# First tile rotated out of PSUM before its norm, norm weights spread by a matmul, compact rope tables, reordered queues

## Chip, cores and metric

One core of one Trainium2 chip runs the whole program. The metric is the device time of one execution in microseconds (us). The kernel before has a median of 270.34 us over 3 runs.

## What is computed

A transformer block with adaptive layer norm on x of shape (4, 512, 256), all in fp32. Six modulation rows per batch come from a small product; the attention half has 16 heads of 16 and a window of 128 keys; the second half is a mixture of 8 experts of rank 64, one per token.

```python
mod = silu(c) @ wmod                       # sa, ca, ga, sb, cb, gb; |ga|, |gb| kept at 0.25 or more
h = layernorm(x) * (1 + ca) + sa
q, k, v = split(h @ Wqkv)                  # 256 columns each
q = q * rsqrt(mean(q * q) + 1e-6) * q_norm_w      # k likewise, over all 256 columns
q, k = rope(q), rope(k)                    # x1*cos - x2*sin, x2*cos + x1*sin in each head of 16
probs = softmax(q @ k.T / 4 where 0 <= qi - ki <= 127)
x = x + ga * ((probs @ v) @ Wo)
h = layernorm(x) * (1 + cb) + sb
e = argmax(h @ Wg.T)
x = x + gb * 4 * prob[e] * (h @ A[e].T @ Bw[e].T)
```

## The kernel before

The 2048 tokens are 16 tiles of 128, four per batch; tile t is named in brackets, as score_group(t, n). The five queues (SyncE for DMAs, TensorE, ScalarE, VectorE, GpSimd) are written out by hand, each in its own order, with semaphores between them; each engine works strictly along its list. From tile 4 to tile 11 the lists are loops over s that overlap about four tiles; before and after that, every call is written out. The TensorE loop starts with score_group(4, 1) at line 535.

One tile goes like this. VectorE takes mean and variance of x (x_stats, x_mean), GpSimd raises variance plus epsilon to -0.5 (x_variance, x_deviation), VectorE normalises (x_normed). TensorE transposes (x_T), ScalarE modulates on the way out of PSUM (hidden, into hT). TensorE projects: queries_keys gives 512 columns in bank 6, values 256 columns. ScalarE squares and sums queries and keys (squares), GpSimd takes the inverse root (mean_squares, inverse_rms), ScalarE copies qk out of PSUM with that scale (queries_keys, L688). GpSimd multiplies it by the tables cosw (straight, L1434) and sinw (crossed, L1444), which hold norm weight times cosine or sine; VectorE adds the two (rotated, L977). TensorE transposes that (rotated_T), ScalarE writes queries_T and keys_T, TensorE makes the scores in two groups of eight heads (score_group, L346). VectorE merges the two key tiles under the mask (merge, L988), takes the maximum (L994), subtracts it (L1000); TensorE transposes (scores_T), ScalarE takes the exponential (exps, L723), GpSimd masks (previous, own). TensorE multiplies by the values (heads), turns back (heads_back), VectorE normalises (normalised), TensorE projects (heads_T, project_heads), VectorE adds the residual (residual, L1019), and the expert half follows (x1_T, up, chosen, hidden_T, project_down, result).

Details that matter here. Tile 0 is rotated by straight(0) on GpSimd and crossed_first on VectorE (L971), both from the normalised copy qk. rope_table(j) on VectorE (L1095, L1098) makes the tables for the j-th tile of a batch, six instructions each, from trig_s (sine and cosine for queries with the factor 1/4, and for keys without it) and normw. normw is filled by a DMA that reads the 2 KB of norm weights once per partition (L248). gate_rows and gate_values (L938 to L944) make ga and gb, which go out to DRAM and come back spread over the partitions (L259, L261); fold_first on GpSimd (L1463, L1464) multiplies Wo and the expert weights by them, and project_heads(0) waits for it. keep_busy(n, bank) (L436) issues n matmuls of ones whose result nobody reads, two instructions each; ahead of the loop there are 41 of these matmuls.

## Time and profile before

| | us |
|---|---|
| median of 3 runs | 270.34 |
| lowest, highest | 268.73, 271.82 |
| the profiled execution, its whole time | 270.25 |
| the profiled execution, span from first to last instruction | 268.5 |

The span is what the rows count in; 1.75 us lie around it. PE is TensorE's matmuls, DVE is VectorE, ACT ScalarE, POOL GpSimd, SP SyncE. A timeline row gives the start, the time to the end of its last instruction, engine, line, operation, the tiles written and read, the number of instructions merged into the row, and in brackets how long the engine had nothing to do before it and who released it. Matmuls overlap in the pipeline, so the durations of neighbouring rows overlap a little; the distance of two starts is what the first one costs.

### The profile page before, as it was taken

How to read it: one execution, taken by the hardware profiler on the slowest of the kernel's cores; microseconds unless marked ns; L12 is line 12 of the kernel's file. 1: busy time of each engine (PE TensorE's matmuls, PEld its weight loads, DVE VectorE, ACT ScalarE, POOL GpSimd, SP SyncE). 2: the span in 40 equal slices, each digit the busy share in tenths (PEclk: the TensorE clock that was granted, in tenths of full speed). 3: DMA queues.
4: the chain of work that ended last, by engine and by line, in shares of the span. 5: the costliest groups of instructions: out<-in, count | busy, mean ns of one | idle time of the engine just before them, and what ended most of it. 6: DMA issues, size and time to landing. Idle time of an engine off the chain costs nothing. (4 is left out here: it accounts for less than half of the span.)

```text
span 268.5 us, 8390 instructions
## 1 busy us (share of the span) xinstructions
PE 255.7 (95%) x3002; PEld 195.7 (73%) x3002; DVE 214.7 (80%) x439; ACT 143.8 (54%) x394; POOL 169.9 (63%) x298
## 2 busy tenths in 40 slices
PE   7989888999999999999999999999999999997995
PEld 6777565778777777878777777778787777775783
DVE  4478889998988897978889888979898979787432
ACT  2344744555556656565665665564655664633321
POOL 3053999969685567787794668676974576634210
PEclk9999999999999999999999999999999999999999
DMA  6995000000000000000000000000000000000000
GB/s 208 338 361 174 4 2 2 2 0 22 0 22 5 22 0 23 2 20 4 4 22 0 22 4 21 4 22 0 22 4 20 2 22 5 0 23 2 20 22 20
DMA packets 7256, 9.87 MB, mean 37 GB/s; under 512 B 672, under 2 KB 5936, under 8 KB 7088
## 3 DMA queue, kind: packets, MB, share of 16 engines
q1 hardware_dynamic: 6928, 8.94, 10.1%
q8 instruction: 25, 0.41, 0.7%
q10 hardware_dynamic: 288, 0.39, 0.4%
q14 instruction: 15, 0.12, 0.2%
HBM read 7.23 MB, written 2.11 MB: 35 GB/s over the span
## 5 line engine op out<-in xcount | busy, mean ns | idle before, releaser
L1457 POOL TENSOR_SCALAR_AFFINE_SELECT own_p<-expT 128x512 f32<-128x512 f32 x64 | 41.8, 662 | 19.4 <-ACT expT L723 19.4
L723 ACT ACTIVATE expT<-ps 128x512 f32<-128x512 f32 x64 | 37.0, 596 | 24.3 <-PE ps L273 23.5
L1451 POOL TENSOR_SCALAR_AFFINE_SELECT prev_p<-expT 128x512 f32<-128x512 f32 x48 | 32.0, 675 | 26.1 <-ACT expT L723 26.0
L278 PE MATMUL ps<-wqkv_s,hT 128*128 128x512 f32 (+1 forms) x128 | 47.2, 492 | 0.0
L1000 DVE TENSOR_TENSOR shifted<-ps,negm 128x512 f32<-128x512 f32 x64 | 43.1, 684 | 0.4
L273 PE MATMUL ps<-ident,shifted 128*128 128x128 f32 x256 | 39.1, 277 | 2.4 <-DVE x L1019 1.2
L994 DVE TENSOR_REDUCE negm<-ps 128x8 f32<-128x1024 f32 x32 | 39.1, 1222 | 2.5 <-issue 0.4
L273 PEld LDWEIGHTS ps<-ident,shifted 128*128 128x128 f32 x256 | 29.2, 141 | 9.9 <-issue 5.6
L278 PE MATMUL ps<-up_s,h2T 128*128 128x256 f32 (+2 forms) x132 | 35.9, 396 | 0.1
L988 DVE COPY_PREDICATED ps<-take_prev,ps 128x1024 f32<-128x1024 uint8 x24 | 29.4, 1225 | 8.1 <-PE ps L346 8.0
L428 PE MATMUL ps<-down_g,hmT 128*128 128x256 f32 x128 | 30.5, 381 | 0.2 <-ACT hmT L759 0.2
L428 PEld LDWEIGHTS ps<-down_g,hmT 128*128 128x128 f32 x128 | 23.8, 190 | 8.1 <-issue 5.3
L278 PEld LDWEIGHTS ps<-wqkv_s,hT 128*128 128x128 f32 x128 | 22.2, 192 | 10.1 <-issue 9.1
L346 PE MATMUL ps<-kT,qT 32*64 32x192 f32 (+4 forms) x960 | 27.8, 319 | 0.6 <-ACT kT L708 0.6
L278 PEld LDWEIGHTS ps<-up_s,h2T 128*128 128x128 f32 x132 | 22.3, 189 | 7.5 <-issue 2.9
L368 PE MATMUL ps<-own_p,v_s 128*17 128x128 f32 x512 | 24.9, 273 | 0.0
L1444 POOL TENSOR_TENSOR t<-qk,sinw 128x256 f32<-128x256 f32 x30 | 22.3, 764 | 1.1 <-ACT qk L688 1.1
L346 PEld LDWEIGHTS ps<-kT,qT 32*64 32x64 f32 (+1 forms) x960 | 17.7, 134 | 6.3 <-issue 5.3
L665 ACT ACTIVATE h2T<-ps,mod_s 128x128 f32<-128x128 f32 x32 | 12.9, 454 | 15.9 <-PE ps L273 15.9
L1434 POOL TENSOR_TENSOR t<-qk,cosw 128x512 f32<-128x512 f32 x16 | 20.7, 1291 | 0.9 <-ACT qk L688 0.7
L367 PE MATMUL ps<-prev_p,v_s 128*17 128x128 f32 x384 | 20.8, 275 | 0.4 <-issue 0.3
L1400 POOL TENSOR_TENSOR rs<-ve,pow_s 128x1 f32<-128x1 f32 x32 | 17.7, 552 | 4.6 <-POOL ve L1397 0.4
(90 smaller groups left out, 446.8 us busy)
## 6 DMA issues: line engine op xcount, KB each, us to landing
out<-obuf SPq DMA_DIRECT2D x16, 128.0 KB, 1.7
xs<-x SPq DMA_DIRECT2D x3, 512.0 KB, 9.2
wmod_s<-wmod SPq DMA_DIRECT2D x1, 1024.0 KB, 9.8
gates<-gate_rows SPq DMA_DIRECT2D x1, 1024.0 KB, 4.8
up_s<-up_t SPq DMA_DIRECT2D x1, 528.0 KB, 9.0
wqkv_s<-wqkv SPq DMA_DIRECT2D x1, 512.0 KB, 5.2
down_s<-down SPq DMA_DIRECT2D x1, 512.0 KB, 9.9
xs<-x SPq DMA_DIRECT2D x1, 384.0 KB, 7.8
```

Of the source, the lines that this page charges most:

```text
L273: last = pe.transpose(dst[:, i * P:(i + 1) * P], src, ident[:, :])
L278: last = pe.matmul(dst, lhs_t(k), rhs(k), start=(k == 0), stop=(k == parts - 1))
L346: last = pe.matmul(dst, qT[rows, t % 2, n, queries], flat[:, keys], start=True, stop=True)
L368: last = pe.matmul(dst, v_s[:, t % JT, h, :], own_p[:, c, i, :], start=(t % JT == 0), stop=True)
L428: last = pe.matmul(ps[:, B_DN, 0:D], hmT[:, t % 2, k, :], down_g[:, (t // JT) % 2, k, :], start=(k == 0), stop=(k == EC - 1))
L723: act.activation(expT[:, c, :, :].rearrange("p h q -> p (h q)"), ps[:, B_T[c], :], ACT.Exp).then_inc(a_exp[c], 1)
L988: dve.copy_predicated(own, pick, other).then_inc(v_pick[n], 1)
L994: dve.tensor_reduce(negm[:, n, :, :], own, AX.X, ALU.max, negate=True).then_inc(v_max[n], 1)
L1000: dve.tensor_tensor(shifted[:, t % 2, c, :, :], own[:, :, cc, :], negm[:, n, :, cc].unsqueeze(2).to_broadcast([P, CH, P]), ALU.add).then_i ...
L1444: pool.tensor_tensor(dst[:, :, a, :], src[:, :, 1 - a, :], sin[:, :, a, :], ALU.mult).then_inc(g_t2, 1)
L1451: pool.affine_select(out=prev_p[:, c, :, :], in_=expT[:, c, :, :], compare_op=ALU.is_ge, fill=0.0, base=-1, pattern=[[0, CH], [-1, P]], ch ...
L1457: pool.affine_select(out=own_p[:, c, :, :], in_=expT[:, c, :, :], compare_op=ALU.is_ge, fill=0.0, base=0, pattern=[[0, CH], [1, P]], chann ...
```

## The change

- The norm weights arrive as one row of 2 KB in one partition (nrow). TensorE multiplies a column of ones by that row into bank 1, ScalarE copies the result to normw. The DMA that spread them is gone. The new DMA stands second in SyncE's queue; the one for trig moves ahead of the query and key weights. On ScalarE's queue the two first DMAs change places.
- trig_s holds cosine, minus sine and sine once, 8 numbers each. The factor 1/4 of the queries moves to queries_T. rope_table(j) takes three instructions of twice the length instead of six.
- Tile 0: TensorE projects queries (bank 6) and keys (bank 2) separately. After ScalarE's squares of each half, VectorE multiplies that half straight out of PSUM by cosw and sinw (turned_first), adds the two products (added_first), and multiplies by the inverse root last (rotated_first). straight(0), crossed_first, and ScalarE's queries_keys(0) are gone.
- rope_table(2) and (0) stand ahead of x_stats(1) on VectorE; gate_values stands behind the first two subtractions of tile 0 instead of ahead of merge(0, 0).
- qT has four buffers instead of two.
- Of the 41 keep_busy matmuls ahead of the loop 20 remain, 9 of them behind the first projection. The norm matmul is new. gate_rows moves from ahead of x_T(1) to behind the projections of tile 1; queries_keys(1) goes ahead of score_group(0, 0); values(2) goes behind heads(0, 1).
- The written-out orders of all queues for tiles 0 to 3 and from 12 on are others (calls change places with neighbours); the loops stay, but for the renamed semaphore (a_qk is now qk_out) and counts that fit tile 0's missing increments.

```diff
-        trig_s = sb("trig_s", [P, JT, 2, 2, HD])
+
+        trig_s = sb("trig_s", [P, JT, 3, HALF])
+        nrow = sb("nrow", [1, 2 * D])
         normw = sb("normw", [P, 2, D])
...
-        qT = sb("qT", [P, 2, GROUPS, P])
+        qT = sb("qT", [P, QDEEP, GROUPS, P])
         kT = sb("kT", [P, PAIR, GROUPS, JT, P])
...
+        first_qk = [ps[:, B_QK, 0:D], ps[:, KEYS_BANK, 0:D]]
...
             sp.dma_start(c_s[:, :, :], c_t).then_inc(ld_c, 16)
+            sp.dma_start(nrow[:, :], norms.unsqueeze(0)).then_inc(ld_norm, 16)
             sp.dma_start(wmod_s[:, 1, 0:2 * D], mod_t[:, 1, 0:2 * D]).then_inc(ld_mod, 16)
+            sp.dma_start(trig_s[:, :, :, :], trig).then_inc(ld_trig, 16)
             sp.dma_start(wqkv_s[:, :, 0:2 * D], w_t[:, :, 0:2 * D]).then_inc(ld_wqk, 16)
-            sp.dma_start(trig_s[:, :, :, :, :], trig).then_inc(ld_trig, 16)
-            sp.dma_start(normw[:, :, :].rearrange("p i d -> p (i d)"), norms.partition_broadcast(P)).then_inc(ld_trig, 16)
             sp.dma_start(wqkv_s[:, :, 2 * D:3 * D], w_t[:, :, 2 * D:3 * D]).then_inc(ld_wv, 16)
             sp.dma_start(xs[:, 0, 1:JT, :], x_t[1:JT].rearrange("j p d -> p j d")).then_inc(ld_x[1], 16)
...
                 bank_free(pe, after)
-                project(ps[:, B_QK, :], lambda k: hT[:, t % 2, k, :], lambda k: wqkv_s[:, k, 0:2 * D], DC, p_qk)
+                if t == 0:
+                    for i in range(2):
+                        project(first_qk[i], lambda k: hT[:, 0, k, :], lambda k: wqkv_s[:, k, i * D:(i + 1) * D], DC, (p_first, p_qk)[i])
+                else:
+                    project(ps[:, B_QK, :], lambda k: hT[:, t % 2, k, :], lambda k: wqkv_s[:, k, 0:2 * D], DC, p_qk)
 
...
             pe.wait_ge(c_const, 1)
             keep_busy(WARM, 3)
+            pe.wait_ge(ld_norm, 16)
+            pe.matmul(ps[:, NORM_BANK, :], ones_f[0:1, :], nrow[:, :], start=True, stop=True).then_inc(p_norm, 1)
             pe.wait_ge(c_ident, 1)
             pe.wait_ge(c_zero, 1)
-            modulation_rows(0, 7)
-            modulation_T(0, 7, (m_shift_s[0], 0))
+            modulation_rows(0, 0)
+            modulation_T(0, 6)
             x_T(0)
+            keep_busy(3, 3)
+            queries_keys(0, (m_cols_s[0], 0))
+            values(0, (a_hT, 0))
             keep_busy(5, 3)
-            queries_keys(0)
-            values(0, (a_hT, 0))
-            keep_busy(12, 3)
-            gate_rows(1)
             x_T(1, (a_v, 0))
-            keep_busy(2, 3)
+            keep_busy(4, 3)
             rotated_T(0)
-            keep_busy(6, 3)
-            score_group(0, 0, (m_rows_s, 0))
-            queries_keys(1, (a_qk, 0))
-            modulation_rows(1, 7, (m_cols_s[0], 0))
+            queries_keys(1, (qk_out, 0))
+            score_group(0, 0, (m_shift_s[0], 0))
             values(1, (a_hT, 1))
-            keep_busy(3, 5, (a_k, 0), (a_q, 0))
+            modulation_rows(1, 7)
+            gate_rows(4, (a_v, 1))
+            x_T(2, (m_rows_s, 0))
+            scores_T(0, 0, (qk_out, 1))
             score_group(0, 1)
-            x_T(2, (a_v, 1))
-            keep_busy(3, 5)
-            scores_T(0, 0, (a_qk, 1))
-            keep_busy(2, 5)
-            modulation_T(1, 4, (a_hT, 2))
             scores_T(0, 1, (a_k, 0), (a_q, 0))
             queries_keys(2, (a_exp[0], 0))
-            scores_T(0, 2, (m_cols_s[1], 0))
             rotated_T(1, (a_exp[1], 0))
+            scores_T(0, 2, (a_hT, 2))
             scores_T(0, 3, (m_shift_s[1], 0))
             score_group(1, 0)
-            values(2, (a_exp[2], 0))
             heads(0, 0, (a_exp[3], 0))
             heads(0, 1)
+            values(2, (a_exp[2], 0))
             heads_back(0, (a_oT, 0))
             x_T(3, (a_v, 2))
-            scores_T(1, 0, (a_qk, 2))
+            scores_T(1, 1, (a_k, 1), (a_q, 1))
+            modulation_T(1, 6, (qk_out, 2))
             score_group(1, 1)
-            scores_T(1, 1, (a_k, 1), (a_q, 1))
+            scores_T(1, 0, (m_cols_s[1], 0))
+            rotated_T(2, (a_exp[1], 1))
+            heads_T(0, (a_hT, 3))
             queries_keys(3, (a_exp[0], 1))
-            heads_T(0, (a_hT, 3))
-            rotated_T(2, (a_exp[1], 1))
             project_heads(0, (a_onT, 0))
...
 
+            def squares_first(i):
+
+                act.wait_ge((p_first, p_qk)[i], 1)
+                act.activation(sq[:, i, :], first_qk[i], ACT.Square, scale=D ** -0.5, accum_out=ssq[:, 0, i:i + 1]).then_inc(a_sq, 1)
...
-                act.activation(qT[:, t % 2, :, :].rearrange("p n k -> p (n k)"), ps[:, B_KQ, 0:D], ACT.Identity).then_inc(a_q, 1)
+                act.activation(qT[:, t % QDEEP, :, :].rearrange("p n k -> p (n k)"), ps[:, B_KQ, 0:D], ACT.Identity,
+                               scale=HD ** -0.5).then_inc(a_q, 1)
 
             def exps(t, c):
...
+            act.dma_start(wmod_s[:, 0, 0:2 * D], wmod[0:P, 0:2 * D]).then_inc(ld_mod, 16)
             act.dma_start(xs[:, 0, 0, :], x_t[0]).then_inc(ld_x[0], 16)
-            act.dma_start(wmod_s[:, 0, 0:2 * D], wmod[0:P, 0:2 * D]).then_inc(ld_mod, 16)
             act.wait_ge(ld_c, 16)
             act.activation(ec[:, :, :], c_s[:, :, :], ACT.Exp, scale=-1.0).then_inc(m_exp, 1)
-            modulation_rows(0, 7)
-            modulation(0, 7)
+            act.wait_ge(p_norm, 1)
+            act.activation(normw[:, :, :].rearrange("p i d -> p (i d)"), ps[:, NORM_BANK, :], ACT.Identity).then_inc(a_norm, 1)
+            modulation_rows(0, 0)
+            modulation(0, 6)
             hidden(0)
-            squares(0)
+            squares_first(0)
+            squares_first(1)
             values(0)
-            queries_keys(0)
-            gate_rows(1)
             hidden(1)
+            keys_T(0)
             queries_T(0)
-            keys_T(0)
             squares(1)
             values(1)
+            queries_keys(1)
             modulation_rows(1, 7)
...
-            def crossed_first():
-                dve.wait_ge(c_rope[0], 6)
-                done(dve, a_qk, 0)
-                dst, src, sin = [a.rearrange("p i (h a d) -> p (i h) a d", h=NH, a=2)
-                                 for a in (t2[:, 0, :, :], qk[:, 0, :, :], sinw[:, 0, :, :])]
+            def turned_first(i):
+
+                dve.wait_ge(c_rope[0], 3)
+                dve.wait_ge(a_sq, i + 1)
+                dve.tensor_tensor(t1[:, 0, i, :], first_qk[i], cosw[:, 0, i, :], ALU.mult).then_inc(v_first, 1)
+                dst, src, sin = [a.rearrange("p (h a d) -> p h a d", h=NH, a=2) for a in (t2[:, 0, i, :], first_qk[i], sinw[:, 0, i, :])]
                 for a in range(2):
-                    dve.tensor_tensor(dst[:, :, a, :], src[:, :, 1 - a, :], sin[:, :, a, :], ALU.mult).then_inc(g_t2, 1)
+                    last = dve.tensor_tensor(dst[:, :, a, :], src[:, :, 1 - a, :], sin[:, :, a, :], ALU.mult)
+                    last.then_inc((qk_out if i == 0 and a else v_first), 1)
+
+            def added_first():
+                dve.wait_ge(v_first, 5)
+                dve.wait_ge(qk_out, 1)
+                dve.tensor_tensor(t1[:, 0, :, :], t1[:, 0, :, :], t2[:, 0, :, :], ALU.add).then_inc(v_first, 1)
+
+            def rotated_first():
+
+                dve.wait_ge(v_first, 6)
+                dve.wait_ge(g_rqk, 1)
+                for i in range(2):
+                    last = dve.tensor_scalar(rr[:, 0, i, :], t1[:, 0, i, :], rqk[:, 0, i:i + 1], None, ALU.mult)
+                last.then_inc(v_rr, 1)
...
                 done(dve, p_kq, t - 2)
-                done(dve, g_t1, t)
-                done(dve, g_t2, t, 2)
+                done(dve, g_t1, t - 1)
+                done(dve, g_t2, t - 1, 2)
                 dve.tensor_tensor(rr[:, t % 2, :, :], t1[:, t % 2, :, :], t2[:, t % 2, :, :], ALU.add).then_inc(v_rr, 1)
...
 
-                dve.wait_ge(ld_trig, 32)
-                for i in range(2):
-                    w = normw[:, i, :].rearrange("p (h d) -> p h d", h=NH)
-                    dve.tensor_tensor(cosw[:, j, i, :].rearrange("p (h d) -> p h d", h=NH), w,
-                                      trig_s[:, j, i, 0, :].unsqueeze(1).to_broadcast([P, NH, HD]), ALU.mult).then_inc(c_rope[j], 1)
-                    for a in range(2):
-                        dve.tensor_tensor(
-                            sinw[:, j, i, :].rearrange("p (h a d) -> p h a d", h=NH, a=2)[:, :, a, :],
-                            w[:, :, HALF * (1 - a):HALF * (2 - a)],
-                            trig_s[:, j, i, 1, HALF * a:HALF * (a + 1)].unsqueeze(1).to_broadcast([P, NH, HALF]),
-                            ALU.mult).then_inc(c_rope[j], 1)
+                dve.wait_ge(ld_trig, 16)
+                dve.wait_ge(a_norm, 1)
+                w, sin = [a.rearrange("p i (h a d) -> p (i h) a d", h=NH, a=2) for a in (normw[:, :, :], sinw[:, j, :, :])]
+                every = [P, 2 * NH, HALF]
+                dve.tensor_tensor(cosw[:, j, :, :].rearrange("p i (n d) -> p (i n) d", d=HALF),
+                                  normw[:, :, :].rearrange("p i (n d) -> p (i n) d", d=HALF),
+                                  trig_s[:, j, 0, :].unsqueeze(1).to_broadcast([P, 4 * NH, HALF]), ALU.mult).then_inc(c_rope[j], 1)
+                for a in range(2):
+                    dve.tensor_tensor(sin[:, :, a, :], w[:, :, 1 - a, :], trig_s[:, j, 1 + a, :].unsqueeze(1).to_broadcast(every),
+                                      ALU.mult).then_inc(c_rope[j], 1)
...
             x_mean(0)
             x_normed(0)
+            rope_table(2)
             rope_table(0)
             x_stats(1)
             x_mean(1)
+            turned_first(0)
+            turned_first(1)
+            x_normed(1)
+            added_first()
+            rotated_first()
             x_stats(2)
+            x_stats(3)
             x_mean(2)
-            x_stats(3)
-            crossed_first()
-            x_normed(1)
-            rotated(0)
+            rope_table(1)
             x_mean(3)
-            gate_values()
-            rope_table(1)
+            x_normed(2)
             merge(0, 0)
             maximum(0, 0)
+            subtract(0, 0)
             subtract(0, 1)
-            subtract(0, 0)
-            x_normed(2)
+            gate_values()
+            merge(0, 1)
+            rotated(1)
+            maximum(0, 1)
+            subtract(0, 2)
+            subtract(0, 3)
+            x_normed(3)
             x_stats(4)
-            merge(0, 1)
-            maximum(0, 1)
+            x_stats(5)
             x_mean(4)
-            subtract(0, 2)
-            rotated(1)
-            subtract(0, 3)
-            x_stats(5)
-            x_stats(6)
-            rope_table(2)
             merge(1, 0)
-            x_normed(3)
             maximum(1, 0)
+            subtract(1, 1)
+            denominators(0)
...
             x_variance(0)
             x_deviation(0)
+            x_variance(1)
             fills()
             mean_squares(0)
+            x_deviation(1)
             inverse_rms(0)
-            x_variance(1)
-            x_deviation(1)
-            straight(0)
             x_variance(2)
             x_deviation(2)
             mean_squares(1)
             inverse_rms(1)
+            x_variance(3)
             crossed(1)
             straight(1)
+            x_deviation(3)
+            mean_squares(2)
+            own(0, 0)
+            previous(0, 1)
             own(0, 1)
-            own(0, 0)
...
-    return np.ascontiguousarray(np.stack([k * np.float32(HD ** -0.5), k], 1))
+    return np.ascontiguousarray(np.stack([cos, -sin, sin], 1))
 
 
...
```

## Rows read from the trace of the kernel before

**Rows 1.** The page: busy time of the engines, share of the span, instructions

```profile
PE 255.7 (95%) x3002; PEld 195.7 (73%) x3002; DVE 214.7 (80%) x439; ACT 143.8 (54%) x394; POOL 169.9 (63%) x298
```

**Rows 2.** Busy time by stretch: stretch, length, busy (instructions) per engine, clock, DMA, GB/s

```profile
30.00:35.00 5.00, 4.03 (x47) 2.69 (x48) 4.56 (x12) 3.57 (x11) 4.71 (x9) 1.00 0.01 3
...
60.00:75.00 15.00, 15.00 (x201) 11.66 (x199) 13.11 (x26) 8.56 (x24) 12.22 (x21) 1.00 0.04 11
...
210.00:225.00 15.00, 15.00 (x190) 11.13 (x183) 12.52 (x26) 8.83 (x26) 10.39 (x18) 1.00 0.04 11
225.00:240.00 15.00, 14.38 (x225) 11.17 (x224) 12.76 (x24) 7.00 (x16) 6.75 (x11) 1.00 0.04 11
240.00:255.00 15.00, 12.99 (x152) 9.60 (x137) 9.08 (x23) 5.74 (x15) 5.60 (x10) 1.00 0.03 10
```

**Rows 3.** Timeline of TensorE, from the start to the scores of tile 0

```profile
1.16 3.78 PE L436 MATMUL ps<-ones_f 128*128 128x128 f32 x16 [1.16 <-POOL ones_f L1480]
5.57 1.10 PE L285 MATMUL ps<-wmod_s,silu 128*32 128x128 f32 x16 [0.63 <-DMA wmod_s<-wmod]
...
7.84 2.34 PE L436 MATMUL ps<-ones_f 128*128 128x128 f32 x10
9.97 3.07 PE L278 MATMUL ps<-wqkv_s,hT 128*128 128x512 f32 x8
12.88 2.84 PE L436 MATMUL ps<-ones_f 128*128 128x128 f32 x24
...
17.30 0.44 PE L273 MATMUL ps<-ident,xn 128*128 128x128 f32 x2 [0.99 <-DVE xn L963]
...
19.89 0.73 PE L346 MATMUL ps<-kT,qT 32*128 32x128 f32 x16
```

**Rows 4.** Timeline of TensorE, later: projection 2, heads_back(0), project_heads(0), x1_T(0), loop start

```profile
27.89 1.91 PE L278 MATMUL ps<-wqkv_s,hT 128*128 128x512 f32 x4
...
36.54 0.63 PE L273 MATMUL ps<-ident,oT 128*128 128x128 f32 x4 [0.87 <-ACT oT L729]
...
42.05 1.10 PE L278 MATMUL ps<-wo_g,onT 128*128 128x256 f32 x4
...
47.34 0.44 PE L273 MATMUL ps<-ident,xn 128*128 128x128 f32 x2 [0.63 <-DVE xn L1035]
...
82.18 0.69 PE L346 MATMUL ps<-kT,qT 32*64 32x64 f32 x32
```

**Rows 5.** TensorE from 10.5 to 80 us: the keep_busy matmuls, count, busy, mean ns

```profile
L436 PE MATMUL ps<-ones_f 128*128 128x128 f32 x56 | 7.2, 275 | 0.0
```

**Rows 6.** Timeline of VectorE: a table, tile 0's rotation, its first merge

```profile
9.54 0.42 DVE L1095 TENSOR_TENSOR cosw<-normw,trig_s 128x256 f32<-128x256 f32 x1 [3.45 <-DMA normw<-norms]
9.89 0.48 DVE L1098 TENSOR_TENSOR sinw<-normw,trig_s 128x128 f32<-128x128 f32 x2
...
11.43 0.43 DVE L952 BATCH_NORM_STATS2 st<-xs 128x6 f32<-128x256 f32 x1 [0.32 <-DMA xs<-x]
...
15.09 1.83 DVE L971 TENSOR_TENSOR t<-qk,sinw 128x256 f32<-128x256 f32 x2 [2.07 <-ACT qk L688]
...
17.17 0.68 DVE L977 TENSOR_TENSOR rr<-t 128x512 f32<-128x512 f32 x1
...
20.79 1.23 DVE L988 COPY_PREDICATED ps<-take_prev,neg_s 128x1024 f32<-128x1024 uint8 x1 [0.47 <-PE ps L346]
...
40.15 0.42 DVE L1013 TENSOR_TENSOR on<-ps,rden 128x256 f32<-128x256 f32 x1
```

**Rows 7.** Timeline of ScalarE: the modulated tile 0

```profile
8.15 0.81 ACT L665 ACTIVATE hT<-ps,mod_s 128x128 f32<-128x128 f32 x2
```

**Rows 8.** Timeline of GpSimd: inverse root, tile 1's rotation, a fold

```profile
13.41 0.71 POOL L1400 TENSOR_TENSOR rqk<-ssqe,pow_s 128x2 f32<-128x2 f32 x1
...
25.65 2.49 POOL L1444 TENSOR_TENSOR t<-qk,sinw 128x256 f32<-128x256 f32 x2 [1.13 <-ACT qk L688]
28.09 1.28 POOL L1434 TENSOR_TENSOR t<-qk,cosw 128x512 f32<-128x512 f32 x1
...
36.99 0.72 POOL L1463 TENSOR_TENSOR wo_g<-wo_s,gates 128x256 f32<-128x256 f32 x1
```

**Rows 9.** Timeline of SyncE: the gate rows going out and coming back

```profile
18.86 1.32 SPq L259 DMA_DIRECT2D gate_rows<-grow  x4
22.41 0.35 SPq L261 DMA_DIRECT2D gates<-gate_rows  x1
```

**Rows 10.** DMA issues: KB and median us to landing

```profile
gates<-gate_rows SPq DMA_DIRECT2D x1, 1024.0 KB, 4.8
...
normw<-norms SPq DMA_DIRECT2D x1, 256.0 KB, 6.8
...
trig_s<-trig SPq DMA_DIRECT2D x1, 128.0 KB, 4.9
```

314 lines of the change are left out of this document (157 added, 157 removed).

## Prediction, made before the changed kernel ran

> **What bounds the kernel now.** Read the page's busy shares first [rows 1]: TensorE 95%, VectorE 80%. Then busy time by stretch [rows 2]: from 60 us on TensorE is busy 15.00 of 15 us while VectorE has 12.5 to 13.1. Only the tail (14.38 and 12.99 of 15) and the first 50 us (4.03 of 5 from 30 to 35) have gaps. So in the middle TensorE's own work is the time, and every microsecond by which it enters the loop earlier is one off the end, as long as no other engine falls behind.
>
> Next the timeline of TensorE from the start [rows 3, 4]. The first projection starts at 9.97, the loop at 82.18: 72.2 us. In these lie 7.2 us of keep_busy matmuls [rows 5], 56 instructions for 28 matmuls, and bracketed gaps of 4.2 us in seven places, 0.99, 0.87 and 0.63 among the longest. What remains is work that must be done: 72.2 - 7.2 - 4.2 = 60.8 us. The fillers stand where TensorE has nothing ready, so they are waiting in other clothes: the head is bound by the latency of tile 0 through all engines. Its timeline on VectorE [rows 6] shows the parts: rotation ends at 17.85, first merge at 20.79.
>
> **The head, step by step.** I carry every start forward from the rows, in each queue's new order.
>
> Start. The norm matmul has 512 columns, two instructions. The level of the clock matters: the granted clock column says 1.00 (2.4 GHz) in every stretch [rows 2], yet the 10 filler instructions at 7.84 took 2.34 us and the 24 at 12.88 took 2.84, 0.234 against 0.118 each [rows 3]. So before about 10 us matmuls run at half rate. The first query-key instruction took the same 512 columns; its group of four costs 1.9 warm [rows 4], so two cost 0.95 warm, 1.8 at half rate. The warm-up fillers end near 4.8, the norm matmul then near 6.5, so modulation_rows(0) starts at 6.5 instead of 5.57 and hT, which ended at 8.96 [rows 7], comes near 9.8. Before, 5 fillers held TensorE till 9.97 although hT was there at 8.96. Now 3 of them end near 10.1. The first projection starts at 9.95, as before: the norm matmul (cost 0.9) eats what two fillers fewer give. The query and key weights are issued one place later; a queue step is about 0.5 us, and they have slack.
>
> Tables. normw landed at 9.5 (issued 2.69, 6.8 us [rows 10]). Now it is copied near 7.2, and trig lands near 7.1. A table was 4 half-pieces and two 0.42 us instructions, 1.5 us [rows 6]; with three longer ones I take 1.4. Two tables run from 7.3 to 10.2, in time for x_stats(1), which waits for its DMA (11.43 before [rows 6], some 0.7 earlier now that the 256 KB are gone).
>
> Rotation of tile 0. Queries are projected at 11.1, their squares and sum end at 11.7. turned_first(0) reads PSUM: one 256-wide product at 0.42, as the normalisation at 40.15, and two 128-wide at 0.2 apart as in the table: 0.8 us [rows 6]. It ends at 12.6, turned_first(1) (squares at 12.7) at 13.6. x_normed(1) follows to 14.05, added_first 0.68 to 14.7, rotated_first twice 0.4 to 15.4. The inverse root (0.71 [rows 8]) is done on GpSimd by 14.3, hidden under these. Before, the rotation ended at 17.85, so it is 2.4 us earlier. The two crossed products took 1.83 us, 0.9 each, while GpSimd multiplied; the new ones run while GpSimd does only one-column work. The far bound for turned_first is that 0.9 an instruction, 2.7 us a half: rotation then at 18.8, 1 us later than before; I take the nearer row since one operand is in PSUM.
> That GpSimd and VectorE disturb each other is in the Trainium skill, SBUF — State Buffer, section Who interferes with whom: a VectorE instruction with two SBUF inputs contends with a GpSimd one that reads SBUF, one with a single SBUF input does not. By that rule turned_first is safe even beside GpSimd, and the 2.7 us bound falls away; the 1.83 us row agrees.
>
> Scores of tile 0. rotated_T(0) at 15.5, queries and keys copied by 17.3; queries_keys(1) fills TensorE from 16.1 to 18.05, scores(0, 0) end at 18.8 (20.6 before), values(1), modulation and gate rows till 20.9. x_T(2) waits for ScalarE's gate copy: a new gap of 0.75. merge, maximum and subtract on VectorE (1.25, 1.25, 0.65) bring the first scores_T to 22.1 (26.46 before, behind fillers).
>
> Tile 1's rotation on GpSimd can start when qk(1) is copied, 21.2 (25.65 before), and takes 2.49 + 1.28 [rows 8] to 24.9. rotated_T(1) at 26.1; two gaps near 0.5 and 0.9 here. The last scores_T of tile 0 ends at 28.8, scores(1, 0) at 29.9, heads(0) at 30.95, values(2) under out_T's wait, heads_back(0) at 32.0 against 36.54 [rows 4]. gate_values, moved behind two subtractions, ends at 23.5 (18.84 before). From grow to landed gates it took 22.41 - 18.86 + 4.8 = 8.35 us [rows 9, 10], so they land at 31.9. GpSimd is free for fold_first at 33.0, 4.6 us for six products [rows 8], done at 37.6. project_heads(0) starts at 38.0, against 42.05: 4.05 earlier. The cover is 1.1 us: gates later than 33.0 delay all behind them one for one. SyncE's first output stands far behind.
>
> VectorE then: residual(0) at 39.1, merge(2, 0) to 41.3, x1_normed to 41.75; x1_T(0) at 41.9 against 47.34 [rows 4]. It gains another 1.4 since rope_table(3) (1.5 us) goes behind it. scores(2, 1) waits for subtract(2, 0) (0.25), scores_T(2, 0) for chosen(0) (0.35); queries_keys(4) starts at 49.7 against 54.95. From there rows show TensorE without gaps up to 82.18, so the walk gives the loop at 76.9, 5.3 earlier.
>
> Second way, by work: 9.95 + 60.8 + 0.2 (tile 0's projection in halves) + 9 fillers at 0.237 = 2.1 + gaps of the walk, 0.75 + 0.5 + 0.9 + 0.2 + 0.25 + 0.35 and small ones = 3.1, gives 76.1. I take 76.8, near the walk, which includes the drains: **5.4 us** from the head.
>
> Four qT buffers, the factor in queries_T and the renamed waits cost nothing: ScalarE is busy 8.6 to 9 of 15 us [rows 2] and no TensorE gap waits for qT.
>
> **The tail.** Its gaps between 225 and 255 are 0.62 + 2.01 = 2.6 us [rows 2]. The orders from 12 on swap neighbours: scores(14, 0) and (14, 1) go earlier, one_hot(13) ahead of merge(15, 1). No work is removed. Bounds: all but 1.6 of the gaps stays (gain 1.0), or a swap adds a gap of 0.7. I take a gain of 0.3.
>
> **Sum.** 270.25 (profiled execution, 268.5 span and 1.75 around it) - 5.4 - 0.3 = 264.55. The median before is 270.34, 0.1 above that execution: **264.6 us**.
>
> **Rivals.**
> 1. The gates come late. For: their chain now starts 4.7 us later and has 1.1 us cover. Against: six queue steps that are all measured. If they land at 35 rather than 31.9, 2 us of the head are lost: 266.6.
> 2. VectorE is the bound of the head. For: 4.56 of 5 us from 30 to 35 [rows 2], and nearly every wait of my walk is for it. Then only the 2.4 us of the rotation and the tail's 0.3 come through: 267.6. Against: fillers and gaps before, 11.4 us, were in part for GpSimd and the first DMAs, and two tables now run in VectorE's idle 3.45 us [rows 6].
> 3. The slower side: TensorE runs at half rate for longer. 41 fillers become 20, and 21 of them covered the waits for tile 0. If matmuls stayed at the 0.234 level [rows 3] from 10 to 25 us, the 11 us of real work there cost up to 11 more: 270.3 - 5.7 + 11 = 275.6. It decides from 5.7 us of work at the low level on. Against: the walk has no gap over 0.9 us, and TensorE had one of 0.99 at 17.3 and kept 0.118 after it.
> The Trainium skill, TensorE: Matmul & The Clock Gate, Part 1, section What's actually happening, says that throttled is the default and activity releases it. It speaks against fewer fillers; the trace agrees in that the rate was the low one at first and doubled while matmuls ran.
> 4. Nothing of the rotation helps since x_stats(1) waits for its DMA to 11.4: costs 0.5, inside the range.
>
> **Chances and range.** Forecast 0.64, rival 1 0.13, rival 2 0.14, rival 3 0.05, a tail slip that eats most 0.04. A measurement of this kernel tells about 1% (2.7 us) from nothing. Faster by over 1% (below 267.6): the forecast, rival 1, a third of rival 2: 0.81; within 1%: 0.13; slower: 0.06. Range: down to 262.3 (clock up one stage earlier 0.9, tail gain 0.7 more, walk short by 0.7), up to 267.6 at rival 2.
>
> **What would show it.** In the profile after: first projection at 9.7 to 10.2, tile 0's rotation ending at 15.4, turned_first's three instructions 0.8 us together, project_heads(0) near 38.0, x1_T(0) near 41.9, the loop's first scores at 76.8, and TensorE still at 15 of 15 in the middle. A rotation as late as 17, fold_first waiting for the gates, or matmuls of 0.234 us past 11 us would make it wrong.

## The result and the profile after

| | before | changed |
|---|---|---|
| median of 18 runs each, us | 268.64 | 267.1 |
| lowest, highest | 268.36, 271.82 | 266.48, 271.31 |
| profiled execution: time, span | 270.25, 268.5 | 266.54, 264.8 |

The ratio is 0.9926, with a 95% interval of 0.9906 to 0.9947: 2.0 us or 0.74% less. That is inside the 1% band that was called "within 1%", where the forecast was 264.6 and over 1% faster. The ratio leaves out the five executions of the changed kernel at 270.93 to 271.31 us, whose mean granted clock was 0.993 or 0.994; the medians count them.

The page after, against [rows 1]:

```profile
PE 250.8 (95%) x2966; PEld 190.2 (72%) x2966; DVE 216.0 (82%) x433; ACT 143.3 (54%) x393; POOL 168.7 (64%) x297
```

Busy time by stretch, against [rows 2] (length, busy and instructions of TensorE, weight load, VectorE, ScalarE, GpSimd; clock, DMA, GB/s):

```profile
60.00:75.00 15.00, 14.79 (x202) 11.39 (x195) 12.66 (x28) 8.91 (x26) 10.75 (x18) 1.00 0.04 11
...
210.00:225.00 15.00, 13.96 (x181) 9.90 (x179) 13.51 (x22) 7.32 (x21) 9.10 (x16) 1.00 0.04 12
225.00:240.00 15.00, 13.34 (x185) 10.24 (x186) 12.30 (x23) 6.39 (x16) 6.72 (x12) 1.00 0.03 10
```

The middle is TensorE's, as before. But from 210 to 240 TensorE now idles 2.7 us where [rows 2] shows 0.6. Some of that is the whole kernel standing 4 to 5 us further on at the same time of the span, so a better measure is from the loop's start to the end of the span: 268.5 - 82.18 = 186.3 us before and 264.8 - 77.07 = 187.7 after. The tail got longer.

Timeline of TensorE after, start and head, against [rows 3, 4] (start, us, engine, line, operation, tiles, count, idle before and what ended it):

```profile
4.69 1.12 PE L456 MATMUL ps<-nrow,ones_f 1*128 1x512 f32 x2
5.74 0.67 PE L296 MATMUL ps<-wmod_s,silu 128*32 128x128 f32 x16
...
8.60 2.83 PE L289 MATMUL ps<-wqkv_s,hT 128*128 128x256 f32 x12 [0.55 <-issue]
...
15.93 0.73 PE L361 MATMUL ps<-kT,qT 32*128 32x128 f32 x16
...
20.23 0.41 PE L284 MATMUL ps<-ident,xn 128*128 128x128 f32 x2 [1.27 <-ACT graw L672]
...
24.84 0.66 PE L284 MATMUL ps<-ident,rr 128*128 128x128 f32 x4 [0.63 <-DVE rr L1013]
26.70 1.26 PE L284 MATMUL ps<-ident,shifted 128*128 128x128 f32 x8 [1.21 <-DVE shifted L1036]
...
37.75 1.03 PE L289 MATMUL ps<-wo_g,onT 128*128 128x256 f32 x4
...
41.98 0.38 PE L284 MATMUL ps<-ident,xn 128*128 128x128 f32 x2
...
77.07 0.69 PE L361 MATMUL ps<-kT,qT 32*64 32x64 f32 x32
```

Loop start 77.07 looks like the forecast 76.8, project_heads(0) at 37.75 like 38.0 and x1_T(0) at 41.98 like 41.9. It is a coincidence of two errors. In this execution the 16 modulation instructions took 0.67 us and the first projection began at 8.60; in [rows 3] they took 1.10 and it began at 9.97. TensorE had its high rate ahead of the first projection, which therefore began 1.4 us earlier than the forecast's starting point, and the rest of the head was slower than forecast by 1.6. Which of the two belongs to the change is what the first experiments settle.

### The profile page after: what moved, and what is told of

Read it like the earlier page. It is cut to its first block, busy times and chain, and to the rows that moved or that the text cites. A ratio compares the mean times of both kernels' runs of the same rounds, so it can differ in the third digit from the quotient of the medians.

```text
span 264.8 us, 8310 instructions
## 1 busy us (share of the span) xinstructions
PE 250.8 (95%) x2966; PEld 190.2 (72%) x2966; DVE 216.0 (82%) x433; ACT 143.3 (54%) x393; POOL 168.7 (64%) x297
## 4 chain that ended last, share of the span: by engine, by line
PE 80%; DVE 11%; issue 4%; ACT 2%; POOL 1%; DVEq 0%; ACTq 0%; POOLq 0%
PE ps L289 29%; PE ps L284 22%; PE ps L443 10%; PE ps L361 8%; PE ps L383 4%; PE ps L382 4%; DVE ps L1024 2%; DVE negm L1030 2%; PE ps L451 2%; DVE shifted L1036 1%; ACT expT L742 1%; POOL ve L1434 1%; ACT h2T L678 1%; DVE on L1049 0%; DVE gtmp L963 0%
## 5 line engine op out<-in xcount | busy, mean ns | idle before, releaser
L289 PE MATMUL ps<-wqkv_s,hT 128*128 128x256 f32 (+1 forms) x132 | 47.1, 481 | 0.9 <-issue 0.5
L289 PEld LDWEIGHTS ps<-wqkv_s,hT 128*128 128x128 f32 x132 | 22.9, 190 | 10.5 <-issue 8.9
L1483 POOL TENSOR_TENSOR t<-qk,sinw 128x256 f32<-128x256 f32 x30 | 21.1, 725 | 0.9 <-ACT qk L706 0.9
L1434 POOL TENSOR_TENSOR ve<-mv,eps_ln 128x1 f32<-128x1 f32 x32 | 7.1, 223 | 22.4 <-DVE mv L1066 12.9
```

The source lines that it names most:

```text
L289: last = pe.matmul(dst, lhs_t(k), rhs(k), start=(k == 0), stop=(k == parts - 1))
```

## Experiments

Four of them separate head and tail, and tell how far one kernel's executions differ. "Head" is everything ahead of the TensorE loop, "tail" the written-out orders from tile 12 on.

**1. The kernel before, again.** No edit.

> The kernel before, once more, unchanged. Its profiled execution was 270.25 us, yet 18 runs of it have a median of 268.64, 1.6 below. Theory A (TensorE's clock): in that execution the matmuls ran at the low level until 10 us; in the usual execution they reach the high one earlier, so the same kernel enters the loop near 80.6 instead of 82.18 and ends near 266.9 (span). Theory B (the gap is later, in the middle or the tail): the loop starts at 82.2 again and the difference lies behind it. Ratio 1.00.

Measured: median 268.74, ratio 0.9986 (0.996 to 1.0012). Its profiled execution spans 266.6 where the one of before spans 268.5, with the same code. Timeline of its TensorE:

```profile
5.32 0.67 PE L285 MATMUL ps<-wmod_s,silu 128*32 128x128 f32 x16 [0.45 <-DMA wmod_s<-wmod]
...
8.26 2.82 PE L278 MATMUL ps<-wqkv_s,hT 128*128 128x512 f32 x8
...
80.22 0.69 PE L346 MATMUL ps<-kT,qT 32*64 32x64 f32 x32
```

In [rows 3] the 10 filler instructions at 7.84 still took 0.234 each, and the projection at 9.97 took 3.07 instead of 2.82. So TensorE reaches its high rate at about 5 us or only after 10 us, from one execution of the same kernel to the next. They are called early and late below. That moves the loop's start by 82.18 - 80.22 = 2.0 us and the end by 1.9. 7 of these 12 runs lie at 268.35 to 268.83 and 5 at 269.69 to 270.2.

**2. The changed kernel, again.** No edit.

> The changed kernel again, beside the others. Ratio 0.9926 as measured (-2.0 us); loop entered at 77.1. Of its 18 runs five took 271 us with a mean granted clock of 0.993 against 1.000 in the rest. Theory A (fewer fillers let the clock fall for a while in some executions): such executions appear here too and not, or less often, for the kernel before. Theory B (chance, the same for both): as often in both.

Measured: median 268.39, ratio 0.9928 (0.9897 to 0.9959). This execution got the late rise. Timeline of its TensorE:

```profile
4.88 2.07 PE L456 MATMUL ps<-nrow,ones_f 1*128 1x512 f32 x2
6.88 1.10 PE L296 MATMUL ps<-wmod_s,silu 128*32 128x128 f32 x16
...
10.39 2.87 PE L289 MATMUL ps<-wqkv_s,hT 128*128 128x256 f32 x12
...
78.88 0.69 PE L361 MATMUL ps<-kT,qT 32*64 32x64 f32 x32
```

Now like can be set beside like:

| us | early: before, changed | late: before, changed |
|---|---|---|
| first projection | 8.26, 8.60 | 9.97, 10.39 |
| loop start | 80.22, 77.07 | 82.18, 78.88 |
| first projection to loop | 71.96, 68.47 | 72.21, 68.49 |
| loop start to end of span | 186.4, 187.7 | 186.3, 187.7 |
| span | 266.6, 264.8 | 268.5, 266.6 |

The head gives 3.15 to 3.3, the tail takes 1.3 to 1.4 back, and 1.8 to 1.9 is left, near the 2.0 of the ratio.

**3. The changed head with the old orders from tile 12 on.**

```diff
             score_group(12, 1)
+            scores_T(12, 1, (v_hm, 10), (a_lsum, 10))
...
+            scores_T(13, 2, (v_x1, 12))
+            x1_T(12, (a_k, 14), (a_q, 14))
             score_group(14, 0)
...
```

> The changed kernel, but behind the loops (from score_group(12, 1) on) every queue has the order of the kernel before. Theory A (the new tail order loses what the head won: 1.4 us between the two profiles): loop entered at 77.1 as in the changed kernel, end 1.3 to 1.4 us earlier than it, span 263.4, 265.1 us, ratio to before 0.987. Theory B (the tail loses since it is reached with the other engines in a different state, whatever the order): ratio as for the changed kernel, 0.9926.

Measured: ratio 0.9885 (0.9844 to 0.9927), 3.1 us, from 6 executions; loop start to end 265.5 - 78.98 = 186.5.

**4. The old head with the new orders from tile 12 on.** The opposite exchange.

> The kernel before with the changed kernel's order behind the loops only. Theory A: 1.3 to 1.4 us slower than before, ratio 1.005. Theory B: no difference, 1.000. My prediction said a gain of 0.3 us from these orders, 0.999.

Measured: ratio 1.0043 (1.0015 to 1.0071), 1.2 us slower; loop start to end 267.9 - 80.41 = 187.5. Who TensorE waits for from 190 us on, changed tail on the old head (total us, times, longest):

```profile
...
PE ps L273 <- DVE on L1013: 0.9, 2, 0.7
PE ps L278 <- ACT onT L734: 0.4, 2, 0.2
...
PE ps L278 <- ACT h2T L665: 0.3, 1, 0.3
```

and with both as before (experiment 1):

```profile
PE ps L273 <- DVE hm L1079: 1.3, 2, 1.1
...
PE ps L273 <- DVE on L1013: 0.2, 1, 0.2
```

All waits together are 3.8 us with the new orders and 2.8 with the old ones. The new ones put 0.7 on the wait for on, 0.2 on onT and 0.3 on h2T, and take 0.3 off that for x. The longest gap stands in both, ahead of the same transposition of scores. Timeline of TensorE, with the new orders and with the old ones:

```profile
242.33 0.63 PE L273 MATMUL ps<-ident,shifted 128*128 128x128 f32 x4 [0.99 <-issue]
```

```profile
241.11 0.63 PE L273 MATMUL ps<-ident,shifted 128*128 128x128 f32 x4 [1.11 <-DVE hm L1079]
```

The profile puts it down to nothing (issue) in the one and to hm in the other; it isn't part of the loss. Experiments 3 and 4 add up (-3.1 + 1.2 = -1.9), so head and tail don't act on each other by more than the intervals leave open (1.1 and 0.8 us each way).

**5 and 6. One exchange of the tail undone, in the changed kernel.** First on TensorE:

```diff
+            scores_T(13, 2, (v_x1, 12))
+            x1_T(12, (a_k, 14), (a_q, 14))
             score_group(14, 0)
-            x1_T(12, (a_k, 14), (a_q, 14))
             scores_T(13, 3, (v_out, 11))
-            scores_T(13, 2, (v_x1, 12))
```

> The changed kernel with one exchange in TensorE's tail: scores_T(13, 2) and x1_T(12) again ahead of score_group(14, 0). The tail from the loop's start to the end of the span is 187.7 us in the changed kernel, 186.3 in the kernel before. Theory A (the late x1_T(12) makes up(12, 0) wait 0.55 us for h2T, and that comes through): 187.2. Theory B (VectorE's orders around tile 14 are the cause): 187.7.

Then on VectorE:

```diff
+            rotated(15)
+            denominators(13)
             merge(14, 1)
+            normalised(13)
             maximum(14, 1)
-            denominators(13)
-            normalised(13)
             subtract(14, 3)
-            rotated(15)
```

> The changed kernel with VectorE's order around merge(14, 1) as before: rotated(15), denominators(13), merge(14, 1), normalised(13), maximum(14, 1). Theory A (normalised(13) and rotated(15) too late, heads_T(13) waits 0.68): tail of 187.0 us or less from the loop's start. Theory B (the order on TensorE is the cause): 187.7.

Measured, in one execution each: loop start to end 264.7 - 77.14 = 187.6 and 265.5 - 77.39 = 188.1, against 187.7; the theories A had 187.2 and 187.0. Undoing either alone wins back 0.15 at most or loses 0.4. In the first, the wait of 0.5 for h2T is gone and that for on is 0.5 instead of 0.9, but a new one of 0.7 for shifted stands in their place; in the second, the wait for on grows to 1.2. That the orders as a whole cost 1.3 is shown; that neither of these two exchanges alone carries it is shown; which ones do stays open.

**7. The old rotation of tile 0 in the changed head** (old tail, as experiment 3, and so in all that follow).

```diff
-            turned_first(0)
-            turned_first(1)
+            crossed_first()
             x_normed(1)
-            added_first()
-            rotated_first()
+            rotated(0)
```

> e2 with tile 0 rotated as before (one projection of queries and keys, normalised copy by ScalarE, straight(0) on GpSimd, crossed_first and the sum on VectorE), all else of the changed head kept. Theory A (what the head won is the rotation's 2.4 to 2.9 us of latency and little else): rotation ends 7.9 us after the first projection's start instead of 5.0, loop 2.5 to 2.9 us later than e2, ratio 0.998. Theory B (the new orders win most and would hide it): loop less than 1.5 us later, 0.993.

Measured: ratio 1.0131 (1.0085 to 1.0177); loop at 84.96 against 78.98 in experiment 3, both with the first projection at 10.38: 6.0 later, where both theories expected less. Timeline of its TensorE:

```profile
17.91 0.69 PE L284 MATMUL ps<-ident,xn 128*128 128x128 f32 x2 [3.53 <-DVE xn L980]
18.40 1.91 PE L447 MATMUL ps<-ones_f 128*128 128x128 f32 x8
```

Busy time by stretch (columns as above):

```profile
15.00:20.00 5.00, 2.08 (x10) 2.09 (x11) 4.29 (x9) 1.42 (x4) 2.07 (x3) 0.74 0.79 257
```

The rotation ends at 18.5, 8.1 after the first projection's start, as before the change (7.9), and 3.0 later than in experiment 3. TensorE, which has nothing to do meanwhile, waits 3.53 us and comes back at half rate: the 8 instructions at 18.40 took 0.239 each (the 1.2 GHz level), and the granted clock of the stretch is 0.74. Set beside experiment 3's trace, x_T(1) is 3.6 us late, since x_normed(1) stands behind the rotation's products on VectorE. The half rate makes it 4.9 by queries_keys(1), and so it stays till 33.5. There TensorE, after a wait of 1.20 for shifted, falls to the low level again (scores(1, 0) took 2.09 instead of 1.15, granted 0.71 from 35 to 40 us), which makes 6.0. In the experiment the removed fillers stay removed, so it prices the rotation in the new head and not in the old one, and 2.4 of its 6.0 us are the clock. All four executions had a granted clock of 0.987 or 0.994.

**8. Norm weights spread by the DMA again.**

```diff
-            sp.dma_start(nrow[:, :], norms.unsqueeze(0)).then_inc(ld_norm, 16)
...
+            sp.dma_start(normw[:, :, :].rearrange("p i d -> p (i d)"), norms.partition_broadcast(P)).then_inc(ld_trig, 16)
...
-            pe.matmul(ps[:, NORM_BANK, :], ones_f[0:1, :], nrow[:, :], start=True, stop=True).then_inc(p_norm, 1)
```

> e2 (changed head, old tail) with the norm weights again spread over the partitions by the DMA, no norm matmul, no copy. Theory A (the spreading by a matmul pays, since it costs TensorE 1.1 us at the high and 2.1 at the low clock level but brings the tables 3 us earlier): the first projection starts 0.4 us or more earlier, the tables start at 9.5 instead of 6.6, turned_first(0) near 12.8 instead of 10.3, the loop 1.5 to 2.5 us later, ratio 0.996. Theory B (it is a wash, the matmul's delay cancels the table's): within 0.5 us of e2, 0.9885.

Measured: ratio 0.9981 (0.9957 to 1.0005), so 2.6 us of experiment 3's 3.1 are gone. Timeline of its VectorE:

```profile
10.43 0.69 DVE L1127 TENSOR_TENSOR cosw<-normw,trig_s 128x512 f32<-128x512 f32 x1 [2.61 <-DMA normw<-norms]
...
13.53 0.41 DVE L986 TENSOR_TENSOR t<-ps,cosw 128x256 f32<-128x256 f32 x1
```

and of its TensorE:

```profile
5.93 0.67 PE L296 MATMUL ps<-wmod_s,silu 128*32 128x128 f32 x16 [1.25 <-DMA wmod_s<-wmod]
...
9.63 3.48 PE L289 MATMUL ps<-wqkv_s,hT 128*128 128x256 f32 x12
```

The tables start at 10.43 (6.56 with the matmul in the changed kernel, and 7.69 in its late execution), so turned_first stands behind them till 13.53, although the queries' squares, which it waits for, were there at 11.9. From the first projection to the loop it is 80.31 - 9.63 = 70.7 us, against 78.98 - 10.38 = 68.6 in experiment 3.

Not all of this is the tables. Without the norm matmul TensorE waits 1.25 us behind the warm-up fillers, and then 0.40 and 0.55. It had the high rate at 5.93 (0.67 for the 16 modulation instructions) and lost it again: the 6 filler instructions at 8.35 took 1.49, the granted clock is 0.77 from 5 to 10 us, and the projection took 3.48 where experiment 3's took 2.97. 6 of the 10 executions show 0.994, and none is faster than 267.45, where experiment 3's early ones are at 265.4 to 265.8. So about 1.6 of the 2.1 us behind the first projection are the late tables, and the norm matmul also does a filler's work. How the 2.6 splits over all executions was not tried. In this kernel the whole new head is worth 0.5 us: rotating out of PSUM gives little unless the tables come early.

**9. gate_values out of PSUM.** The gate rows stay in a PSUM bank, and no instruction of gate_values has two inputs in SBUF. ScalarE's copy of the gate rows and x_T(2)'s wait for it are gone with it.

```diff
-        graw = sb("graw", [P, QCOLS])
-        gtmp = sb("gtmp", [P, QCOLS])
+        graw, gtmp = ps[:, 5, 0:QCOLS], ps[:, 5, QCOLS:2 * QCOLS]
...
-                dve.scalar_tensor_tensor(out=gtmp[:, :], in0=graw[:, :], scalar=-1.0, in1=graw[:, :], op0=ALU.mult,
-                                         op1=ALU.max).then_inc(m_gdve, 1)
+                dve.tensor_scalar(gneg[:, :], graw[:, :], -1.0, 0.25, ALU.mult, ALU.max).then_inc(m_gdve, 1)
```

> e2 with the gate values computed from PSUM: the gate rows go to bank 5, VectorE reads them there, every one of its four instructions has at most one operand in SBUF, ScalarE's copy and x_T(2)'s wait for it are gone. Theory A (the moved gate_values took 2.4 us instead of 1.0 since its instructions waited for GpSimd's products of tile 1, and all of VectorE's chain behind it is late by that): gate_values 1.0 us although GpSimd multiplies at the same time, rotated(1) 1.0 us or more earlier, the loop 0.9 to 1.3 us earlier than e2 at the same clock level, ratio 0.985. Theory B (VectorE's delay there is hidden, the loop's start hangs on something else, as GpSimd's folds): gate_values short, loop no more than 0.3 us earlier, ratio 0.9885.

The cause it tests, in the changed kernel, on the timeline of VectorE:

```profile
20.55 0.22 DVE L959 TENSOR_SCALAR gsgn<-graw 128x128 f32<-128x128 f32 x1
20.69 0.81 DVE L960 SCALAR_TENSOR_TENSOR gtmp<-graw 128x128 f32<-128x128 f32 x1
21.54 1.18 DVE L963 TENSOR_SCALAR gtmp<-gtmp 128x128 f32<-128x128 f32 x1
22.75 0.29 DVE L965 SCALAR_TENSOR_TENSOR grow<-gsgn,gtmp 128x128 f32<-128x128 f32 x1
```

and of GpSimd at the same time:

```profile
19.89 1.46 POOL L1483 TENSOR_TENSOR t<-qk,sinw 128x256 f32<-128x256 f32 x2 [0.86 <-ACT qk L706]
21.32 1.31 POOL L1473 TENSOR_TENSOR t<-qk,cosw 128x512 f32<-128x512 f32 x1
```

Timeline of VectorE in the experiment:

```profile
21.06 0.28 DVE L954 TENSOR_SCALAR gsgn<-ps 128x128 f32<-128x128 f32 x1
21.25 0.28 DVE L955 TENSOR_SCALAR gneg<-ps 128x128 f32<-128x128 f32 x1
21.57 0.30 DVE L957 TENSOR_TENSOR ps<-ps,gneg 128x128 f32<-128x128 f32 x1
21.90 0.29 DVE L959 SCALAR_TENSOR_TENSOR grow<-gsgn,ps 128x128 f32<-128x128 f32 x1
22.11 2.01 DVE L1018 COPY_PREDICATED ps<-take_prev,neg_s 128x1024 f32<-128x1024 uint8 x1
```

and of GpSimd:

```profile
21.76 1.27 POOL L1467 TENSOR_TENSOR t<-qk,cosw 128x512 f32<-128x512 f32 x1
```

In the changed kernel gate_values takes 2.5 us, and its two long instructions end at 21.50 and 22.72, just behind the ends of GpSimd's products at 21.35 and 22.63. With PSUM operands it takes 1.1 us beside the same products. But now merge(0, 1) begins at 22.11, inside GpSimd's last product, and takes 2.01 instead of 1.23: the wait has moved to the next instruction that reads twice from SBUF (mask and data). Counted from the first projection's start (9.10 here, 8.60 after), rotated(1) begins 0.57 earlier than in the changed kernel. Of 1.4 us removed more than half went into the next waits.

What reaches the loop can't be read from this execution, since the clock fell in it (granted 0.75 from 20 to 25 us). Timeline of its TensorE:

```profile
23.06 3.31 PE L289 MATMUL ps<-wqkv_s,hT 128*128 128x512 f32 x4
```

The same projection took 1.96 in the changed kernel. Experiment 11 is this kernel with 8 more fillers, and its profiled execution kept the clock:

```profile
10.32 2.83 PE L289 MATMUL ps<-wqkv_s,hT 128*128 128x256 f32 x12
...
78.22 0.69 PE L361 MATMUL ps<-kT,qT 32*64 32x64 f32 x32
```

From the first projection to the loop it took 67.9 us, against 68.5 in the changed kernel and 68.6 in experiment 3. So 0.6 to 0.7 us come through, less than the 0.9 to 1.3 of theory A and more than the 0.3 of theory B. Ratio 0.9898 (0.9854 to 0.9942), no different from experiment 3; the fastest run is 264.59 against its 265.44.

**10 to 12. The fillers.** Ten more in idle places of experiment 3's kernel; eight more in experiment 9's; and the kernel before with 20 instead of 41 ahead of the loop and nothing else changed.

```diff
+            keep_busy(4, 5)
...
+            keep_busy(2, 5, (a_exp[1], 0))
...
+            keep_busy(4, 4, (a_hT, 2))
```

> e2 (changed head, old tail) with 10 more keep_busy matmuls in TensorE's idle places of the head: 4 ahead of x_T(2) (1.3 us idle), 2 ahead of rotated_T(1) (0.6), 4 ahead of scores_T(0, 2) (1.2). Of 36 executions of the changed head so far 9 showed a mean granted clock of 0.993 or 0.994 and took 4.4 us more than the fastest; of 53 of the kernel before none. Theory A (the missing fillers let the clock fall in some executions): none below 0.998 here, the fastest executions as in e2 (265.4 to 265.8), fast-run ratio 0.9885. Theory B (chance or another cause): one in four is again near 270.

```diff
+            keep_busy(3, 7, (m_shift_s[1], 0))
...
+            keep_busy(2, 5, (a_exp[1], 0))
...
+            keep_busy(3, 4, (a_hT, 2))
```

> Changed head, old tail, gate values from PSUM (e6), and 8 keep_busy matmuls in the idle places left: 3 ahead of scores_T(0, 0), 2 ahead of rotated_T(1), 3 ahead of scores_T(0, 2). Theory A (the three effects add up, fillers keep the clock): no execution with a mean clock under 0.998, fastest near 264.4, ratio 0.985, 4 us faster than before. Theory B (the fillers stand in the way once the gaps are shorter): fastest above 265.

```diff
-            keep_busy(5, 3)
+            keep_busy(3, 3)
...
-            keep_busy(12, 3)
+            keep_busy(5, 3)
...
-            keep_busy(3, 5, (a_k, 0), (a_q, 0))
```

> The kernel before with only the changed kernel's keep_busy matmuls (20 ahead of the loop instead of 41), nothing else. Theory A (fillers only fill waits, and their absence lets the clock fall now and then): fastest executions within 0.3 us of before, and some of them with a mean granted clock near 0.993 and 3 to 5 us more. Theory B (the fall belongs to the changed order, not to the number of fillers): same times as before, no such execution, ratio 1.000. Theory C (fillers stood in the way): fastest executions 0.5 us or more faster.

The mean granted clock of the executions, by kernel:

| kernel | fillers ahead of the loop | runs below 0.999 | ratio |
|---|---|---|---|
| before: experiment 1 and all runs beside the experiments | 41 | 0 of 76 | |
| old head, new tail | 41 | 0 of 12 | 1.0043 |
| changed kernel, both times | 20 | 8 of 30 (0.993 or 0.994), 270.9 to 271.3 us | 0.9926, 0.9928 |
| changed kernel, one exchange of the tail undone (experiments 5, 6) | 20 | 0 of 2 | |
| changed head, old tail | 20 | 1 of 6 (0.994), 269.97 us | 0.9885 |
| the same with 10 more | 30 | 0 of 6 | 0.9891 (0.9855 to 0.9928) |
| gate_values out of PSUM | 20 | 1 of 6 (0.994), 265.82 us | 0.9898 |
| the same with 8 more | 28 | 0 of 7 | 0.9913 (0.9879 to 0.9948) |
| changed head, old tail, norm weights by DMA | 20 | 6 of 10 (0.994), 267.45 to 270.01 us | 0.9981 |
| changed head, old tail, old rotation | 20 | 4 of 4 (0.987 to 0.994), 271.49 to 273.71 us | 1.0131 |
| before with 20 | 20 | 8 of 12 (0.986 to 0.994), 270.4 to 272.1 us | 1.0053 (1.0022 to 1.0085) |

Timeline of TensorE in the last one:

```profile
15.54 0.67 PE L273 MATMUL ps<-ident,xn 128*128 128x128 f32 x2 [1.35 <-DVE xn L959]
16.00 1.91 PE L436 MATMUL ps<-ones_f 128*128 128x128 f32 x8
```

and its busy time in a stretch:

```profile
15.00:20.00 5.00, 3.26 (x18) 2.86 (x18) 3.48 (x14) 1.93 (x5) 0.75 (x2) 0.66 1.05 353
```

With waits of 1.14 us (at 13.5) and 1.35 us in the head instead of fillers, TensorE fell to its low level (granted 0.66 over 15 to 20 us, 0.239 an instruction). With the clock kept, the same kernel ran 268.83, 0.5 above before's best: 21 fillers less give nothing by themselves, and only open the door to the clock. The profiled execution, with one such fall, took 270.41, 1.6 more. In the changed kernel the clock is lower in a quarter of the executions. The fastest of these took 270.9, against 266.5 for the fastest of all and 268.3 for the fastest late one; none of them was profiled, so the cost is 2.6 to 4.4 us, and where in the kernel it falls is not shown. It takes back more than half of the gain: the mean of all 30 executions is 268.3, that of the 94 of before 269.1.

The ten fillers put back cost nothing measurable (0.9891 against 0.9885); with only 6 and 7 runs, that they shut the door is likely and not shown. Experiment 11 did not bring the 0.985 of its theory A: its fastest run is 264.76, but four of seven lie at 267.56 to 267.71 with a clock of 0.999, and why is open.

## Why the prediction missed

**Right.** The first step of the change does what was forecast. The norm matmul and two fillers less leave the first projection nearly where it was; the first table is multiplied from 6.56 and two are done by 9.2, ahead of the queries. The rotation on VectorE in the changed kernel:

```profile
10.31 0.42 DVE L990 TENSOR_TENSOR t<-ps,cosw 128x256 f32<-128x256 f32 x1 [0.23 <-ACT sq L691]
...
12.95 0.62 DVE L1006 TENSOR_SCALAR rr<-t,rqk 128x256 f32<-128x256 f32 x2
```

turned_first is 0.8 us a half, as taken from the nearer row, and the rotation ends 5.0 us after the first projection's start (forecast 5.45, before 7.9). The gates are not late: fold_first begins at 32.09 with no idle time ahead of it (forecast 33.0), so rival 1 fell. The loop's start is handed through the middle: TensorE is at 14.8 to 15 of 15 us from 60 to 210 us.

**Wrong, term by term.** The change was forecast at -5.7 and measured at -2.0. 2.2 us of the miss are the head's, 1.6 the tail's. A third error, in the base, has the other sign and hid part of them in the time itself: 264.6 + 2.2 + 1.6 - 1.7 = 266.7, about the changed kernel with the early rise. So 267.1 lies inside the range, at its upper end, for reasons that the range was not made of.

*The base, 1.7 us too high.* The sum starts from 270.25, which was taken as typical since the median shown was 270.34. But the three runs behind that median were 268.73, 270.34 and 271.82, and [rows 3] show which execution this was: one with the low rate till after 10 us. More often before has it till 5 and ends near 268.5 (65 of 94 executions are below 269.2).

*The head, 5.4 forecast, 3.15 to 3.3 measured.* 0.3 to 0.4 of it is the start. "The first projection starts at 9.95, as before" failed: it begins 0.34 or 0.42 later than before; at the low rate the norm matmul took 2.07 where 1.8 was costed. The rest is the walk from there to the loop, 76.8 - 9.95 = 66.85 by the steps, 68.5 measured. Counted from the first projection's start it was ahead at scores(0, 0) (7.3 against 8.1), level at rotated_T(1) (16.2 against 16.15) and behind by 1.1 at project_heads(0) (29.15 against 28.05). It was 0.3 behind at heads_back(0), 1.4 at x1_T(0) and 1.6 at the loop.

Two steps failed. "gate_values, moved behind two subtractions, ends at 23.5" was costed at 1.0 from a row at which GpSimd had nothing to do; moved beside tile 1's products it took 2.5, and "a new gap of 0.75" for ScalarE's gate copy was 1.27. Experiment 11's trace prices the two together at 0.6 to 0.7 us of the head. An error of the other sign hid part of it: tile 1's crossed product was costed at 2.49 and took 1.46.

The other is the wait that sets project_heads(0). The steps have it start behind fold_first, at 37.6 + 0.4. In the changed kernel GpSimd was done with fold_first at 36.69, and project_heads(0) began at 37.75, behind a projection in TensorE's own queue, with no gap:

```profile
35.96 1.95 PE L289 MATMUL ps<-wqkv_s,hT 128*128 128x512 f32 x4
```

From heads_back(0) to project_heads(0) it took 6.8 us where the steps have 6.0. Which of the calls that now stand between the two should stand elsewhere was not tried.

rope_table(3), 1.4 by the steps, took 2.2. Timeline of VectorE in the changed kernel:

```profile
43.02 1.62 DVE L1136 TENSOR_TENSOR sinw<-normw,trig_s 128x256 f32<-128x256 f32 x2
```

It cost TensorE nothing that shows: from x1_T(0) at 41.98 to the loop TensorE has a single wait in the timeline, 0.21 at 74.33.

*The tail, a gain of 0.3 forecast, a loss of 1.2 to 1.4 measured.* Its bounds were a gain of 1.0 and "a swap adds a gap of 0.7". The lower one priced a single exchange, and the change makes many on all queues; the loss lay outside both.

Rival 2 (267.6, VectorE bounds the head) gave nearly the measured time, and half its mechanism: the two waits of TensorE between 24 and 27 us in the changed kernel are for rr and shifted, both VectorE's. But the head gave more than the 2.4 it allowed, and the tail, a gain of 0.3 in it, was a loss. Rival 4 cost nothing: x_stats(1) waited 0.25 for its DMA at 9.4, and turned_first then waited 0.23 more for the squares.

Rival 3 had 0.05, since "the walk has no gap over 0.9 us". The gaps became 1.27 and 1.21, and in 8 of 30 runs TensorE was at its low level for a part. It cost 2.6 to 4.4 us in these and not the 11 of the rival, and moves the median of the 18 runs by 0.1. As a mechanism it was real, and its chance was too small. Gaps as short as the walk's are no protection either: in experiment 9's profiled execution TensorE was at the low level after waits of 0.96 and 0.33 us.

The Trainium skill's rule in SBUF — State Buffer, section Who interferes with whom, was used in the prediction for turned_first only, and without its exception: a tensor_scalar from SBUF can enter a mode that uses both of VectorE's port pairs, and then contends with GpSimd though it has one input. Experiment 9 agrees with both: the instruction whose two inputs are in SBUF and the second tensor_scalar were held (0.81, 1.18), those that read PSUM were not (0.28 to 0.30). The first tensor_scalar, which also reads SBUF, was not held (0.22); it began at 20.55, just before GpSimd's second crossed product at 20.57. The rule had to be put to every VectorE step that the change moves, gate_values first.

**The better kernel.** The changed head with the old orders from tile 12 on, with or without ten fillers, has the lowest ratios, 0.9885 and 0.9891: some 3 us below before and 1 below the changed kernel. The intervals of the ratios overlap with the changed kernel's; that the old tail is the better one rests on the traces (186.5 us against 187.7) and on experiment 4's 1.0043. With gate_values out of PSUM the single fastest run was 264.59, but the interval is no better.

## What to carry to other kernels

Ask of the profiled execution which of the kernel's executions it is, by a row whose duration shows the clock (16 modulation instructions at 1.10 or 0.67 us here), before a sum is made against its time. An operation that moves is costed by what the other engine does at its new place, and a wait removed there is looked for at the next instruction with the same operands. A step that is forecast to start behind one engine is checked against the queue of its own engine too. Matmuls that keep TensorE busy were cheap here (21 of them cost less than could be measured); take them out only where real work takes their place.
